# Two-layer routed network on one core: an earlier cut of the first layer's slots, and fewer held scatters in the second

### Which function is being tuned?

```python
x = x + _L0_ffn_ref(_L0_cond_ref(fside, cond, x, coeffs), Wg, bg, W1, b1, W2, b2)
# _L0_ffn_ref: top 2 of softmax((x @ Wg + bg) / 5); y = sum over chosen e of gate_e * (gelu(x @ W1[e] + b1[e]) @ W2[e] + b2[e])
x = x + _L1_ffn_ref(_L1_cond_ref(x, cond, Wx, Wh, b), ln_scale, ln_bias, gate_w, Wg, Wu, Wd, sWg, sWu, sWd)
# _L1_cond_ref: h_t = tanh(x_t @ Wx + b + h_(t-1) @ Wh)
# _L1_ffn_ref: swiglu(x, sWg, sWu, sWd) + sum over the chosen 2 experts of w_e * swiglu(x, Wg[e], Wu[e], Wd[e]),
#              chosen by the softmax of layernorm(x) @ gate_w.T
```

### What was edited?

`CUT` goes from 2 to 1: the first table covers 16 slots, made from the choices of blocks 0 to 2, and the second the other 55. With it, the first three blocks' parts (before: five) are loaded once the results of the first 31 slots (before: 47) have landed, and the others after all 71; the additions of the parts are placed anew over the recurrence's bodies, with block 3's in the middle of body 2. The pads at the regions' ends are written after row 12 of the first table instead of row 20. The second table's temporaries, which have grown, lie in another buffer. In the second layer's scatters the wait for the tile before is gone, and of a block's eight only the first and the fifth wait for their step. At the end of the first layer's slots the first transpose of the recurrence's input stands behind the last slot's down product, and the table for SiLU is loaded ahead of the copy that follows it.

```diff
-CUT = 2
-ALL_SLOTS, FULL_SLOTS = TOPK * TOK // P + E - 1, (32, 40)
+CUT = 1
+ALL_SLOTS, FULL_SLOTS = TOPK * TOK // P + E - 1, (16, 40)
...
-ONE_AT = {0: (1,), 1: (4,)}, {0: (2, 3), 2: (5,), 3: (6,), 4: (7,)}
+ONE_AT = {0: (1,)}, {0: (2,), 2: (4, 5), 3: (6,), 4: (7,)}
+LATE_ONE_AT = GROUPS[CUT][-1]
...
-SCATTER_AT, PADS_AT = [0] * NT * TOPK + list(range(NT * TOPK, 2 * NT * TOPK)), (20, 32)
+SCATTER_AT, PADS_AT = [0] * NT * TOPK + list(range(NT * TOPK, 2 * NT * TOPK)), (12, 32)
...
-FIRST_X1_AT, FIRST_TURN_AT = 66, ALL_SLOTS + 2
+FIRST_X1_AT = 66
...
         def temporaries(d):
-            buf = work[:, 0, :] if d >= 2 else stream[:, :]
+            buf = work[:, 0, :] if d >= 2 else parts_buf if d else stream[:, :]
...
             def send(layer, n, t, k):
...
-                sent = tiles_on(layer, q, n) + t
-                if layer and t and n < SPLIT - 1:
-                    pool.wait_ge(scattered[layer][q][k], 16 * sent)
                 pool.indirect_dma_start(regions[layer], bass.IndirectOffsetOnAxis(ap=poss[layer][q][:, t, k:k + 1], axis=0),
...
             def scatter1(m):
...
-                if n < SPLIT:
+                if n < SPLIT and i % (NT * TOPK // 2) == 0:
                     pool.wait_ge(h_done, scatter_step(m) + 1)
                 send(1, n, *divmod(i, TOPK))
...
             def slots0():        # ScalarE
...
                     gelu(j, experts[j % READ])
+                load_tables(ACT.Silu)
                 copy_x1(0)
...
             slots0()
-            load_tables(ACT.Silu)
             act.wait_ge(y_ready[0], HELD_ROWS)
...
             def stream_body(i, p):        # VectorE
...
-                if ahead:
+                if ahead and i != LATE_ONE_AT:
                     sum_x1(i + 1)
...
                     multiply(i - 1, 0)
+                    if i == LATE_ONE_AT:
+                        add_one(i + 1)
+                        sum_x1(i + 1)
                     logits1(i - 1)
...
             def slots0():        # TensorE
...
-                    if j == FIRST_TURN_AT:
-                        pe.wait_ge(state_ready[0], count)
-                        turn_back(0)
...
                     if j >= lag:
                         slot_down(0, j - lag, w2, experts.pop(j - lag) * HID)
+                pe.wait_ge(state_ready[0], count)
+                turn_back(0)
```

### What does the profiler show before the change?

The page is one execution under the profiler, slowest core; times in us unless marked ns, Lnnn a source line. Parts: engine busy times, 40 slices in busy tenths (PEclk is TensorE's granted clock), DMA queues, the critical chain, the costliest instruction groups (busy, mean ns, idle before and its releaser), DMA issues.

```text
span 546.2 us, 10052 instructions
## 1 busy us (share of the span) xinstructions
PE 412.6 (76%) x2444; PEld 344.7 (63%) x2444; DVE 324.9 (59%) x1307; ACT 196.4 (36%) x656; POOL 281.3 (52%) x289
## 2 busy tenths in 40 slices
PE   4897373724778766766999999996886788898970
PEld 3574243713777755665778888876675667776850
DVE  4778366516445544445457687777667356455675
ACT  1212030302545444442355455542342344344530
POOL 1467574770455555556114666671645644454561
PEclk9887785575988799977799899998797899899995
DMA  6991111123333222352400111112322232222546
GB/s 155 287 275 39 40 49 35 55 63 76 101 93 80 70 73 78 106 158 82 127 0 26 36 39 41 45 44 68 82 64 64 84 89 74 69 73 75 197 152 202
DMA packets 48309, 48.74 MB, mean 89 GB/s; under 512 B 8643, under 2 KB 37790, under 8 KB 48254
## 3 DMA queue, kind: packets, MB, share of 16 engines
q1 hardware_dynamic: 38840, 29.42, 20.1%
q0 software_dynamic: 8640, 17.84, 9.6%
q10 hardware_dynamic: 774, 0.84, 0.5%
HBM read 26.94 MB, written 21.12 MB: 88 GB/s over the span
## 4 chain that ended last, share of the span: by engine, by line
PE 59%; DVE 19%; issue 10%; another core or an unknown queue 6%; DMA 2%; ACT 2%; DVEq 1%; SPq 1%; POOL 0%; ACTq 0%; POOLq 0%
PE banks L1319 51%; PE banks L1323 5%; PE banks L1408 2%; DVE stream L831 1%; DVE y_row L1069 1%; DVE stream L829 1%; DVE stream L835 1%; DVE slot_w L1057 1%; DVE stream L826 1%; DVE parts L810 1%; DVE y_row L1072 1%; DMA base<-in_x 1%; DMA parts<-results 1%; ACT middle L655 1%
## 5 line engine op out<-in xcount | busy, mean ns | idle before, releaser
L566 POOL DMA_INDIRECT results<-y_row,y_dest x142 | 138.5, 976 | 132.8 <-DVE y_row L1072 98.0
L533 POOL DMA_INDIRECT regions<-first_w,pos x64 | 62.5, 976 | 50.6 <-issue 28.3
L533 POOL DMA_INDIRECT regions<-parts,pos x64 | 64.0, 1000 | 35.6 <-issue 35.6
L1319 PE MATMUL banks<-wd,middle 128*128 x284 | 47.5, 292 | 15.7 <-ACT middle L655 8.4
L647 ACT ACTIVATE middle<-banks,pcol 128x128 f32<-128x128 f32 x142 | 44.8, 370 | 39.0 <-PE banks L1319 27.8
L674 ACT ACTIVATE hT<-banks,pcol 128x32 f32<-128x32 f32 x128 | 36.8, 288 | 61.1 <-PE banks L1319 47.9
L733 ACT ACTIVATE middle<-banks 128x256 f32<-128x256 f32 x75 | 29.1, 388 | 80.2 <-PE banks L1319 67.7
L1319 PE MATMUL banks<-state,slot_w 128*128 128x128 f32 x284 | 51.3, 310 | 8.6 <-DVE slot_w L1057 6.9
L1319 PEld LDWEIGHTS banks<-hT,wh 128*128 128x128 f32 x256 | 41.3, 199 | 20.4 <-ACT hT L674 13.7
L1069 DVE TENSOR_TENSOR y_row<-banks,first_w 128x128 f32<-128x128 f32 x71 | 20.4, 288 | 56.7 <-PE banks L1319 34.4
L1176 DVE TENSOR_TENSOR middle<-middle,banks 128x256 f32<-128x256 f32 x75 | 31.4, 419 | 37.1 <-ACT middle L733 22.2
(11 more groups left out here) (192 smaller groups left out, 879.1 us busy)
## 6 DMA issues: line engine op xcount, KB each, us to landing
parts<-results SPq DMA_DIRECT2D x15, 512.0 KB, 3.8
hT<-regions SPq DMA_DIRECT2D x71, 65.0 KB
wgu<-regions SPq DMA_DIRECT2D x71, 65.0 KB
results<-y_row,y_dest POOLq DMA_INDIRECT x142
base<-in_x SPq DMA_DIRECT2D x12, 128.0 KB, 3.1
out<-base SPq DMA_DIRECT2D x20, 64.0 KB
regions<-const_sb SPq DMA_DIRECT2D x18, 65.0 KB
first_w<-in_L_ffn_W SPq DMA_DIRECT2D x1, 1024.0 KB, 8.0
```

Source lines behind the costliest of these rows:

```text
L533: pool.indirect_dma_start(regions[layer], bass.IndirectOffsetOnAxis(ap=poss[layer][q][:, t, k:k + 1], axis=0), hrows[layer][:, q, t, k, :] ...
L566: pool.indirect_dma_start(results[layer], bass.IndirectOffsetOnAxis(ap=y_dest[:, s:s + 1], axis=0), y_row[:, s, :], None).then_inc(results ...
L1319: return nc.tensor.matmul(dst, w, v, start=start, stop=stop, **kw)
```

### How long did it take before?

| what | value |
|---|---|
| median of three runs | 543.71 us |
| the profiled execution: its own time | 548.04 us |
| the profiled execution: its span on the core | 546.2 us |
| mean granted TensorE clock | 0.866 |
| TensorE, busy | 412.6 us (76%) |
| VectorE, busy | 324.9 us (59%) |
| ScalarE, busy | 196.4 us (36%) |
| GpSimd, busy | 281.3 us (52%) |
| first layer's scatters (L533, `parts`) | 64, 64.0 us |
| second layer's scatters (L533, `first_w`) | 64, 62.5 us |
| result scatters of both layers (L566) | 142, 138.5 us |

### What was expected?

It took a chain of waits through different engines, with TensorE filling the recurrence, as the bound. Plus 1.6 us on 543.7, less about 1 us, gave 544.3 us, between 538.5 and 549.5 us.

### Faster or slower?

The kernel now needs 3.8% more time.

The changed kernel takes 570.57 us in the median of ten runs (560.53 to 576.25); the kernel before, run beside it ten times, 544.45 us (542.58 to 549.02). The ratio is 1.0378, with a 95% interval of 1.0314 to 1.0442. The profiled execution took 560.44 us, less than any of the ten, and that of the kernel before 548.04; so the two traces show 12.4 us of difference in span where the medians differ by 26.1.

The account below looks back on a forecast made before the run.

Parts of the forecast that it names:

- Removed scatter waits thus lie off the chain: In the recurrence: TensorE busy all 16.0 us of a body, GpSimd only 10.3, so removing the waits changes nothing.
- The second table's four longer operations: Before the first layer's slots, on VectorE: an estimated 1.09 us each for 896 elements, adding 1.1 us to the chain.
- The moved transposes at the end of the slots: End of the first layer's slots: transpose about a microsecond later, down products earlier, counted as 0.5 us of loss.
- the 1 us set against the losses for steadier buffers and less part loading in the tail: A gain of about 1 us, set against the plus of 1.6 us.
- The late addition and sum in body 2: In the recurrence: some 1.3 us more for VectorE, busy 13.2 us there, which its slack holds.
- The way to a slower end that was named: First layer's row loads: pads delay row 16 to near 146 us, TensorE starves around slot 12, time 550 us.

### Why was the prediction wrong?

The main cause of the loss is the removal of the two waits that paced the second layer's scatters, a recurrent step for each scatter and the landing of the tile before. Taken away alone from the kernel before, they raise the time to 571.15 us, a ratio of 1.0543 [1.0462, 1.0624]; put back alone in the changed kernel, they bring it to 543.11 us, a ratio of 0.9974 [0.9933, 1.0014] to the kernel before.

The prediction was 544.3 us, no change that matters. Step by step:

- **"Removed scatter waits thus lie off the chain"** is the step that failed. It was drawn from TensorE busy for all 16.0 us of a stretch and GpSimd for 10.3 us of it. (The stretch was taken for a body of the recurrence; in that trace the bodies take 13.1 to 15.8 us.) That GpSimd had slack was true, and in the recurrence no other engine waited for its scatters. But the waits were not a cost to be saved: they set when GpSimd worked. Without them it issued up to seven scatters with 0.30 us between them in bodies 2 to 6, where it had been at most two; the matmul of a step was then reported late, ScalarE's tanh, which waits for it, began 1.1 to 1.4 us late, and each recurrent step hangs on the one before. In the profiled execution the recurrence grew from 113.1 to 129.2 us, more than the whole difference of the spans (12.4 us).
- **What a late step costs was not in the sum.** Of the 16.1 us only 2.9 are time in which TensorE was not busy; 13.2 are the same matmuls at a lower clock. After a stretch in which TensorE was idle for 2.3 of 8 us the granted clock was 0.50, that is 1.2 instead of 2.4 GHz, for 14 us in which TensorE had no gap at all, and most steps took 1.28 us instead of 0.79. That the gap brought the lower clock on is argued from this order, not shown: the kernel before fell to 0.51 for 3.50 us behind 40.90 us without a gap. In the whole recurrence it was at the lower level for some 41 us, before for 11. The Trainium skill, in "TensorE: Matmul & The Clock Gate", part 1 on the clock gate, says that the throttled state is the default and that activity releases it, and lists two states, at 1.2 and 2.4 GHz; the trace agrees in the levels, 1.00 and 0.50 in its stretches.
- **The second table's four longer operations** were put at 1.09 us each, worked out from two other sizes, and took 1.09 to 1.11 us. That they would delay the first slot by 1.1 us can't be seen: VectorE's idle 6.9 us ahead of them did not appear in the profiled execution after, and the first slot's weights were copied at 128.9 us instead of 131.8. In the five other traces with the new cut it was at 130.8 to 135.6 us, some of them on other chips, so that neither a gain nor a loss stands out.
- **The moved transposes at the end of the slots**, put at 0.5 us of loss, and the 1 us set against the losses for steadier buffers and less part loading in the tail, can't be told from noise. The four transposes took 0.85 us where they took 1.08, from the first weight copy to the first tanh it was 127.4 us after and 127.9 before, and the part behind the recurrence was 0.4 us shorter.
- **The late addition and sum in body 2**, 1.3 us more for VectorE there, were said to be held by its slack. With the waits put back they were still in the kernel, and the recurrence took 113.8 us against 113.1: that held.
- **The way to a slower end that was named**, pads written ahead of row 16 so that TensorE starves around slot 12, did not happen. The first 13 row loads took 8.73 us and the eight pads 4.71 us; so the 22.54 us for 20 rows before were not the queue's own pace, and the first layer took no longer. That the kernel became slower agrees with this warning by luck alone: its reason played no part.

What is open is why TensorE's report comes late. ScalarE's tanh waits although the matmul that it reads has begun 1.5 us earlier and is shown with 0.3 to 0.4 us, and where the trace has the semaphore of that matmul the tanh begins 0.02 us behind it; so the delay lies between TensorE's start on it and its report, and no run shows what GpSimd's scatters have to do with that. With small fills between the scatters, but no wait on others, scatters came about 1.5 us apart as in the kernel before, and the recurrence still took 126.8 us; with the same fills and the waits it took 112.4. So the mean pace alone does not explain it; how a scatter's place behind a step and behind a landing prevents the delay was not shown. Nor did the waits prevent it everywhere: in the kernel before, GpSimd issued six scatters 0.30 us apart late in the recurrence (362.67 to 369.07 us), where a block's scatters did not wait for a landing, and the tanh behind them began 3.56 us after the one before (remote: the profile names no engine for this wait; the matmul's semaphore is on record at 371.22 us):

```profile
369.07 0.96 POOL L533 DMA_INDIRECT regions<-first_w,pos  x1 [0.30 <-issue]
...
371.24 0.29 ACT L674 ACTIVATE hT<-banks,pcol 128x32 f32<-128x32 f32 x1 [3.16 <-remote]
```

### What carries over to other kernels?

A wait of an engine with slack may be what paces it: before it is removed as idle, ask what the engine will do in a row once it is free, and who runs beside it. In a chain of short dependent steps look at the clock behind a gap as well as at the gap: here 13.2 of the 16.1 us that the recurrence lost were the same matmuls at a lower mean clock, and only 2.9 were idle time of TensorE. When a change bundles such a removal with others, run the removal alone: here the rest of the change made no measurable difference.

### What did the runs show of the hardware that was not expected?

Where GpSimd issued scatters with 0.30 us between them, the end of a recurrent step's matmul was reported late, though it neither reads nor writes what the scatters move. In the changed kernel steps of 0.79 to 0.88 us became 1.99 to 2.16 us behind four or more scatters in a row, in bodies 2, 5 and 6, and ScalarE's tanh began 0.02 us behind the late semaphore wherever that is on record. In bodies 2 to 6 steps of over 2 us came in every kernel from which one or both waits were gone, and in none of the three that had both. In body 7 the kernel before had one too (3.56 us, behind six scatters in a row), and so had the changed kernel with both waits put back (2.17 and 2.85 us) and the one with both waits and fills on GpSimd (2.44 us). In "SBUF — State Buffer", under "SBUF: two separate sides", the Trainium skill says that among the engines only VectorE and GpSimd block one another, at a port pair that they share; by that neither TensorE nor ScalarE would be late from that port, and no run here tests it.
